# An LSTM recurrence with residual: forget gate first, one scan for the new cell state, six gate banks

### Which function is being tuned?

```python
xW = einsum('ntd,dk->ntk', x, Wx) + b          # x (8, 256, 256), Wx (256, 1024)
def step(carry, xw_t):
    prev_h, prev_c = carry
    a = xw_t + prev_h @ Wh                     # Wh (256, 1024)
    i = sigmoid(a[:, :H]); f = sigmoid(a[:, H:2*H])
    o = sigmoid(a[:, 2*H:3*H]); g = tanh(a[:, 3*H:])
    next_c = f * prev_c + i * g
    next_h = o * tanh(next_c)
    return (next_h, next_c), next_h
out = x + hs                                   # h0 = cond, c0 = 0
```

### Which lines change?

- The order of work on TensorE within a step is f, then i and g of half 0, f of half 1, then i and g of half 1, then o of half 0 and o of half 1. Each has its own semaphore. The second h half is waited for after four groups of matmuls in place of five.
- The gates lie in six PSUM banks, each used in every step: f, i with g, and o, for each half. The seed of a step is two copies of 48 elements: banks 0 to 2 in the middle of the step before, banks 3 to 5 at its end.
- ScalarE uses Sigmoid for i, f, o, and also for g with its input doubled; the five activations of a step become eight smaller ones, half by half.
- f*c is one multiply. The new c is one scan of 24 elements, which runs through three entries for each batch column: s = g', then s = 2s - 1, then s = i*s + f*c. The second add into SBUF is gone.
- The output gate uses matmuls of 64 columns of weights in place of 32; the one of half 1 with h's first half takes only those columns of the window that are not being overwritten.
- The loop counters of TensorE's waits count in steps, so most waits add a constant.

```diff
--- before.py
+++ after.py
 
     LEAD = 2
     FIRST = BLOCK + LEAD
-    STEP = 3 * 3 * N
+
+    BANKS = 6
+    STEP = 2 * BANKS * N
     assert D == HID and NC == 2 and T % BLOCK == 0
 
-
-    AT = {I: 0, F: 1, G: 2}
-
-    GAIN = {I: 2.0, F: 2.0, O: 2.0, G: 4.0}
+    PLACE = {(F, 0): 0, (I, 0): 2, (G, 0): 3, (F, 1): 4, (I, 1): 6, (G, 1): 7, (O, 0): 8, (O, 1): 10}
+
+    GAIN = {I: 1.0, F: 1.0, O: 1.0, G: 2.0}
 
     H_AT = NC * P
...
         h = sb("h", [P, NC, BODY, N])
         hist = sb("hist", [P, NC, BLOCK, N])
-        gates = sb("gates", [P, 2, NC, 4 * N])
-        tanh_o = sb("tanh_o", [P, NC, N])
-        products = sb("products", [P, NC, 2 * N])
+        f_gate = sb("f_gate", [P, NC, N])
+        o_gate = sb("o_gate", [P, NC, N])
+
+        scan = sb("scan", [P, NC, 2, 3 * N])
+        states = sb("states", [P, NC, 3 * N])
         tanh_c = sb("tanh_c", [P, NC, N])
...
         proj_ps = pb("proj_ps")
         turn_ps = pb("turn_ps")
 
-        def preact(t, part, count):
+        def preact(t, bank, count):
             at = N * ((t - 1) % BODY)
-            return gates_ps[:, t % 2, part, 0:3 * W].rearrange("p (g w) -> p g w", w=W)[:, 0:count, at:at + N]
-
-        def c_ps(t, c):
-            return gates_ps[:, t % 2, c, 3 * W:3 * W + N]
+            return gates_ps[:, bank, 0:2 * W].rearrange("p (g w) -> p g w", w=W)[:, 0:count, at:at + N]
+
+        def scan_by(c):
+            return scan[:, c, 0, :].rearrange("p (n e) -> p e n", e=3)
+
+        def scan_add(c):
+            return scan[:, c, 1, :].rearrange("p (n e) -> p e n", e=3)
+
+        def i_and_g(c):
+            flat = scan[:, c, :, :].rearrange("p k e -> p (k e)")
+            return flat[:, 2:2 + 2 * (3 * N - 2)].rearrange("p (g e) -> p g e", g=2)[:, :, 0:3 * N - 2:3]
+
+        def c_of(c):
+            return states[:, c, :].rearrange("p (n e) -> p e n", e=3)[:, 2, :]
...
-            def seed(t):
+            def seed(t, banks, done):
 
                 if t < LEAD:
-                    act.wait_ge(xproj_ready, NM)
+                    act.wait_ge(xproj_ready, BLOCK)
                 elif (t - LEAD) % BLOCK == 0:
-                    act.wait_ge(xproj_ready, NM * ((t - LEAD) // BLOCK + 1))
+                    act.wait_ge(xproj_ready, BLOCK * ((t - LEAD) // BLOCK + 1))
                 at = N * ((t - 1) % BODY)
-                nc.scalar.copy(gates_ps[:, t % 2, :, 0:3 * W].rearrange("p r (g w) -> p r g w", w=W)[:, :, :, at:at + N],
-                               projected(t).rearrange("p (r g n) -> p r g n", r=3, g=3)).then_inc(gates_seeded, 1)
+                places = projected(t).rearrange("p (r g n) -> p r g n", g=2, n=N)
+                nc.scalar.copy(gates_ps[:, banks, 0:2 * W].rearrange("p r (g w) -> p r g w", w=W)[:, :, :, at:at + N],
+                               places[:, banks, :, :]).then_inc(done, 1)
...
+            early, late = slice(0, 3), slice(3, BANKS)
+
+            def forget(t, c):
+                act.wait_ge(f_done[c], t + 1)
+                nc.scalar.activation(f_gate[:, c:c + 1, :], preact(t, 2 * c, 1), ACT.Sigmoid).then_inc(f_ready[c], 1)
+
+            def enter(t, c):
+                act.wait_ge(ig_done[c], t + 1)
+                nc.scalar.activation(i_and_g(c), preact(t, 2 * c + 1, 2), ACT.Sigmoid).then_inc(ig_ready[c], 1)
+
+            def output(t, c):
+                act.wait_ge(o_done[c], t + 1)
+                nc.scalar.activation(o_gate[:, c:c + 1, :], preact(t, 4 + c, 1), ACT.Sigmoid)
+
+            def cell(t, c):
+                act.wait_ge(c_ready[c], t + 1)
+                nc.scalar.activation(tanh_c[:, c, :], c_of(c), ACT.Tanh).then_inc(tanh_c_done[c], 1)
+
+            seed(0, early, early_seeded)
+            seed(0, late, late_seeded)
             for t in range(T):
-                if t + 1 < T:
-                    seed(t + 1)
                 if t and t % BODY == 0:
                     keep_h(t // BODY - 1)
-                for c in range(NC):
-                    act.wait_ge(ifg_done[c], t + 1)
-                    nc.scalar.activation(gates[:, t % 2, c, 0:3 * N].rearrange("p (g n) -> p g n", n=N), preact(t, c, 3),
-                                         ACT.Tanh, scale=0.25).then_inc(tanh_done[c], 1)
-                act.wait_ge(o_done, t + 1)
-                nc.scalar.activation(tanh_o[:, :, :], preact(t, 2, NC), ACT.Tanh, scale=0.25)
-                for c in range(NC):
-                    act.wait_ge(c_ready[c], t + 1)
-                    nc.scalar.activation(tanh_c[:, c, :], c_ps(t, c), ACT.Tanh, scale=0.5).then_inc(tanh_c_done[c], 1)
+                forget(t, 0)
+                enter(t, 0)
+                forget(t, 1)
+                if t + 1 < T:
+                    seed(t + 1, early, early_seeded)
+                enter(t, 1)
+                output(t, 0)
+                cell(t, 0)
+                output(t, 1)
+                cell(t, 1)
+                if t + 1 < T:
+                    seed(t + 1, late, late_seeded)
...
             def step(t):
-                def multiply(c):
-                    g = gates[:, t % 2, c, :]
-                    dve.wait_ge(tanh_done[c], t + 1)
-                    nc.vector.scalar_tensor_tensor(out=products[:, c, :], in0=g[:, 0:2 * N], scalar=1.0,
-                                                   in1=g[:, 2 * N:4 * N], op0=ALU.add, op1=ALU.mult
-                                                   ).then_inc(products_done[c], 1)
+                def keep(c):
+                    dve.wait_ge(f_ready[c], t + 1)
+                    nc.vector.tensor_tensor(scan_add(c)[:, 2, :], f_gate[:, c, :], c_of(c), ALU.mult).then_inc(fc_ready[c], 1)
 
                 def new_c(c):
-                    dve.wait_ge(products_done[c], t + 1)
-                    add_up(c, c_ps(t, c)).then_inc(c_ready[c], 1)
-
-                def keep_c(c):
-                    add_up(c, gates[:, (t + 1) % 2, c, 3 * N:4 * N]).then_inc(c_kept, 1)
+                    for ready in ((fc_ready, ig_ready), (ig_ready, fc_ready))[c]:
+                        dve.wait_ge(ready[c], t + 1)
+                    nc.vector.tensor_tensor_scan(states[:, c, :], scan[:, c, 0, :], scan[:, c, 1, :], 0.0, ALU.mult, ALU.add
+                                                 ).then_inc(c_ready[c], 1)
 
                 def hidden(c):
                     dve.wait_ge(tanh_c_done[c], t + 1)
-                    nc.vector.scalar_tensor_tensor(out=h[:, c, t % BODY, :], in0=tanh_o[:, c, :], scalar=1.0,
-                                                   in1=tanh_c[:, c, :], op0=ALU.add, op1=ALU.mult
-                                                   ).then_inc(h_ready[c], 1)
-
-                multiply(0)
+                    nc.vector.tensor_tensor(h[:, c, t % BODY, :], o_gate[:, c, :], tanh_c[:, c, :], ALU.mult
+                                            ).then_inc(h_ready[c], 1)
+
+                keep(0)
                 new_c(0)
-                multiply(1)
-                keep_c(0)
+                keep(1)
                 new_c(1)
                 hidden(0)
-                keep_c(1)
                 hidden(1)
...
-            def recur(s, c, part, q, to, third):
-                for j in range(NJ):
-                    col = HID * q + P * to + U * j
-                    last = nc.tensor.matmul(gates_ps[U * j:U * (j + 1), s % 2, part, W * third:W * (third + 1)],
-                                            wh[:, c, col:col + U], h[:, c, :, :].rearrange("p t n -> p (t n)"),
+            def recur(c, q, to, width=U, z0=0, z1=BODY):
+                bank, at = PLACE[q, to] // 2, W * (PLACE[q, to] % 2) + N * z0
+                for j in range(P // width):
+                    col = HID * q + P * to + width * j
+                    last = nc.tensor.matmul(gates_ps[width * j:width * (j + 1), bank, at:at + N * (z1 - z0)],
+                                            wh[:, c, col:col + width], h[:, c, z0:z1, :].rearrange("p t n -> p (t n)"),
                                             start=False, stop=(c == NC - 1), skip_group_check=True)
                 return last
 
-            def step(k, turn, s):
-                t = BLOCK * k + BODY * turn + s
-                pe.wait_ge(gates_seeded, t + 1)
-                pe.wait_ge(h_ready[0], t + 1)
-                for q in (I, F, G):
-                    recur(s, 0, 0, q, 0, AT[q])
-                for q in (I, F):
-                    recur(s, 0, 1, q, 1, AT[q])
-                pe.wait_ge(h_ready[1], t + 1)
-                for q in (I, F, G):
-                    last = recur(s, 1, 0, q, 0, AT[q])
-                last.then_inc(ifg_done[0], 1)
-                recur(s, 0, 1, G, 1, AT[G])
-                for q in (I, F, G):
-                    last = recur(s, 1, 1, q, 1, AT[q])
-                last.then_inc(ifg_done[1], 1)
+            def step(t0, t, s):
+                pe.wait_ge(h_ready[0], t + (s + 1))
+                pe.wait_ge(early_seeded, t + (s + 1))
+                for q in (F, I, G):
```

(129 more changed lines are left out.)

### What did one profiled run look like?

One profiled execution on the slowest core, in us unless ns is written; L12 is line 12 of the kernel. 1 busy time (PEld: TensorE's weight loads), 2 busy tenths in 40 slices (PEclk: granted clock), 3 DMA queues, 4 the chain that ended last, 5 costly groups with the idle time before them and its releaser, 6 DMA issues.

```text
span 546.2 us, 72152 instructions
## 1 busy us (share of the span) xinstructions
PE 476.9 (87%) x33419; PEld 416.6 (76%) x33419; DVE 312.9 (57%) x2239; ACT 255.2 (47%) x1600; POOL 0.7 (0%) x6
## 2 busy tenths in 40 slices
PE   8688888988888888888898888888988898889886
PEld 7577777777777777777777777777777777777775
DVE  1455556556565565656556565565556555655655
ACT  0145444444544454444544454455454544444443
POOL 0000000000000000000000000000000000000000
PEclk8779999999999999999999999999999999999999
DMA  8311111111111111111111111111111111111110
GB/s 257 105 35 34 41 39 44 44 35 39 43 44 43 29 53 34 43 40 43 44 33 53 31 44 44 41 43 34 46 41 39 43 35 48 34 43 43 38 43 22
DMA packets 44673, 25.76 MB, mean 47 GB/s; under 512 B 4972, under 2 KB 44124, under 8 KB 44636
## 3 DMA queue, kind: packets, MB, share of 16 engines
q1 hardware_dynamic: 44204, 23.85, 15.5%
q10 hardware_dynamic: 432, 1.57, 0.8%
HBM read 23.31 MB, written 2.10 MB: 47 GB/s over the span
## 4 chain that ended last, share of the span: by engine, by line
PE 56%; DVE 25%; issue 10%; ACT 7%; DMA 1%; SPq 0%; DVEq 0%
PE gates_ps L340 46%; DVE gates_ps L246 9%; DVE products L253 8%; PE proj_ps L371 7%; ACT gates L214 6%; DVE h L266 5%; DVE gates L246 2%; DMA b_in<-in_L_cond_b_dram 1%; PE turn_ps L328 1%; PE turn_ps L333 1%; DVE xproj L231 0%; ACT tanh_c L220 0%; PE gates_ps L403 0%; ACT tanh_o L217 0%; PE gates_ps L377 0%
## 5 line engine op out<-in xcount | busy, mean ns | idle before, releaser
L340 PEld LDWEIGHTS gates_ps<-h,wh 128*32 128x32 f32 x32768 | 320.9, 109 | 93.6 <-issue 79.5
L340 PE MATMUL gates_ps<-h,wh 128*32 128x32 f32 x32768 | 342.9, 199 | 50.7 <-DVE h L266 40.5
L253 DVE SCALAR_TENSOR_TENSOR products<-gates 128x16 f32<-128x16 f32 x512 | 89.2, 174 | 199.6 <-ACT gates L214 199.3
L214 ACT ACTIVATE gates<-gates_ps 128x24 f32<-128x24 f32 x512 | 97.6, 191 | 208.4 <-PE gates_ps L340 184.7
L371 PE MATMUL proj_ps<-xT,wx_piece 128*128 128x128 f32 x512 | 125.6, 328 | 10.4 <-issue 10.3
L220 ACT ACTIVATE tanh_c<-gates_ps 128x8 f32<-128x8 f32 x512 | 88.9, 175 | 23.2
L371 PEld LDWEIGHTS proj_ps<-xT,wx_piece 128*128 128x128 f32 x512 | 76.9, 189 | 26.4 <-issue 17.2
L246 DVE SCALAR_TENSOR_TENSOR gates_ps<-products 128x8 f32<-128x8 f32 x512 | 89.4, 175 | 8.8
L266 DVE SCALAR_TENSOR_TENSOR h<-tanh_o,tanh_c 128x8 f32<-128x8 f32 x512 | 85.4, 167 | 8.8 <-ACT tanh_c L220 0.7
L246 DVE SCALAR_TENSOR_TENSOR gates<-products 128x8 f32<-128x8 f32 x512 | 81.2, 159 | 0.0
L217 ACT ACTIVATE tanh_o<-gates_ps 128x16 f32<-128x16 f32 x256 | 46.9, 183 | 28.2 <-PE gates_ps L340 3.5
(11 more groups left out here) (41 smaller groups left out, 27.3 us busy)
## 6 DMA issues: line engine op xcount, KB each, us to landing
wx_piece<-in_L_cond_Wx_dram SPq DMA_DIRECT2D x256, 64.0 KB, 1.9
y<-in_x_dram SPq DMA_DIRECT2D x15, 128.0 KB
out_dram<-y SPq DMA_DIRECT2D x15, 128.0 KB
x_rows<-in_x_dram SPq DMA_DIRECT2D x14, 128.0 KB
wx<-in_L_cond_Wx_dram ACTq DMA_DIRECT2D x2, 512.0 KB, 4.6
wh<-in_L_cond_Wh_dram ACTq DMA_DIRECT2D x1, 512.0 KB, 6.7
wh<-in_L_cond_Wh_dram SPq DMA_DIRECT2D x1, 512.0 KB, 6.9
x_rows<-in_x_dram SPq DMA_DIRECT2D x3, 112.0 KB
```

Source lines behind the costliest of these rows:

```text
L214: nc.scalar.activation(gates[:, t % 2, c, 0:3 * N].rearrange("p (g n) -> p g n", n=N), preact(t, c, 3), ACT.Tanh, scale=0.25).then_inc(tan ...
L253: nc.vector.scalar_tensor_tensor(out=products[:, c, :], in0=g[:, 0:2 * N], scalar=1.0, in1=g[:, 2 * N:4 * N], op0=ALU.add, op1=ALU.mult).t ...
L340: last = nc.tensor.matmul(gates_ps[U * j:U * (j + 1), s % 2, part, W * third:W * (third + 1)], wh[:, c, col:col + U], h[:, c, :, :].rearra ...
```

### How fast was the old version?

| | |
|---|---|
| time, median of 3 runs | 546.03 us (545.91 to 547.79) |
| profiled execution: time / span | 548.15 us / 546.2 us |
| granted TensorE clock, mean | 0.983 of full speed |
| busy: TensorE matmul / VectorE / ScalarE | 476.9 / 312.9 / 255.2 us (87% / 57% / 47%) |
| recurrent matmuls (32-column tiles) | 32,768 records, mean 199 ns of one |
| projection matmuls (128x128) | 512 records, mean 328 ns of one |
| seeds (128x72 copy on ScalarE) | 254, mean 226 ns |
| new c, 128x8 on VectorE | 512, mean 175 ns |

### Faster or slower?

Change in run time: +1.7%.

| | before | after |
|---|---|---|
| time, median | 546.16 us (545.91 to 547.79, 4 runs) | 554.9 us (553.5 to 560.09, 4 runs) |
| profiled execution: time / span | 548.15 / 546.2 us | 555.1 / 553.3 us |
| granted TensorE clock | 0.983 | 0.985 |

The ratio is 1.017, with a 95% interval of 1.010 to 1.024: the changed kernel is slower. The granted clock is nearly the same in both, so the difference is not the clock's.

What follows compares the result with a forecast made beforehand. TensorE and the loop through h bound a step almost equally; afterwards TensorE limits at 1.84 us. Saving 0.19 us over 256 steps is 49 us, about 10 given back: 546 - 40 = 506 us, range 482 to 534.

Steps and rivals of the forecast that it cites:

- the term for the output gate on TensorE: Output gate's wide matmuls on TensorE: 0.16 us a step if priced like narrow records, 0.43 us if over twice that.
- the extra change of tile width: Added switch of tile width might pause TensorE; with other costs adding 0.1 us a step, about 570 us; slower 0.08.
- the loop through h: Step's cycle from h through matmuls, output gate and tanh of c to the next h: 1.97 us, falling to about 1.78.
- the eight wide records ahead of the first half's tanh of c: Only these and 96 narrow records precede that tanh, instead of 128 records: 0.16 to 0.24 us less.
- TensorE becomes the limit: TensorE's matmul work per step, 1.63 to 1.90 us, would bound the changed kernel; taken as 1.84 us with leftover waits.

### Why was the prediction wrong?

The forecast was 506 us (482 to 534) and faster; measured were 554.9 us, slower by 1.7%. The main cause is the output gate's matmuls in tiles of 64 columns: with nothing but them put back to 32 columns, the changed kernel took 521.3 us.

The starts of the records show where a step's time goes (us, medians between 100 and 500 us without the steps that end a block, so that the parts need not add up exactly; the last column is the kernel before with nothing but a wide output gate):

| | before | changed | changed, first output half narrow | changed, all narrow | before, wide output gate |
|---|---|---|---|---|---|
| first to 96th recurrent record (f, i, g) | 0.817 | 0.885 | 0.878 | 0.914 | 0.824 |
| 96th (behind it the output gate) to the projection | 0.440 | 0.714 | 0.648 | 0.442 | 0.714 |
| within the projection | 0.209 | 0.213 | 0.213 | 0.213 | 0.213 |
| on to the next step's first matmul | 0.511 | 0.205 | 0.205 | 0.319 | 0.501 |
| one step | 1.975 | 2.018 | 1.944 | 1.874 | 2.253 |
| first matmul to the first half's tanh of c | 1.458 | 1.558 | 1.378 | 1.415 | 1.735 |
| start of h's first half to the next step's first matmul | 0.314 | 0.224 | 0.329 | 0.222 | 0.314 |

- **What failed: the term for the output gate on TensorE.** The forecast gave it 0.16 to 0.43 us a step, worked out from the narrow records' 10.2 ns, and nothing for the extra change of tile width, which it named only as a way to lose. The trace shows 0.44 us from the first to the last of the 16 wide records, 0.126 us between the last narrow and the first wide start, and 0.153 us on to the projection: 0.71 us, where the 32 narrow records took 0.44 us with their steps. That is 0.27 us more. The 96 records of the other gates took 0.07 us more as well (0.885 against 0.817); the order, the waits and the banks all changed there, and no run separates them. Together this is 0.34 us, and the idle time that TensorE lost was 0.511 - 0.205 = 0.31 us. The step grew from 1.975 to 2.018 us, 0.04 us; by the times it was 8.7/256 = 0.03 us.
- **The same records also stand in the loop through h.** The forecast counted the eight wide records ahead of the first half's tanh of c as 8 to 16 narrow ones, 0.08 to 0.16 us, and had that tanh start 0.16 to 0.24 us earlier. From the last narrow start the change of width took 0.126 us and the eight, first to last start, 0.203 us, together 0.33 us, and the tanh started 0.10 us later than before (1.558 against 1.458). With the first output half narrow it started 0.08 us earlier (1.378).
- **The two parts of the price.** With only the first output half narrow again the kernel took 537.5 us, so eight wide records cost 17.4/256 = 0.068 us more than the 16 narrow ones in their place, 0.14 us a step for all. The rest, 0.13 us, is the change of width; by the starts it is 0.126 + 0.153 us in place of one change of 0.13. The Trainium skill's page "TensorEngine Tiling (Array Packing)", section Key Properties, says that changing the tiling mode, not just the tile, drains TensorE; the 0.126 us at each change from 32 to 64 columns agree with it. That TensorE was empty in between is not shown, since the profile's records last 0.2 us and their ends are modelled.
- **The added price as such.** The kernel before, with the wide output gate as its only change, took 607.5 us against 548.5 us, 0.23 us a step (0.28 us by the median step). There it delayed the tanh in the loop through h; in the changed kernel it filled TensorE as well.
- **What held: TensorE becomes the limit.** The forecast had the limit at 1.84 us a step by TensorE; that it limits was right and the size was not, 2.018 us by the starts of the records. TensorE went from 87% to 98% busy.
- **What held in direction only: the loop through h gets shorter.** The forecast put it at 1.78 us. In the changed kernel it was no shorter than TensorE's 2.02 us, because of the wide records in it. With narrow tiles, where it shows, the step is 1.874 us (1.92 us on average, block ends included), with 0.18 us of waiting for h. So without the wide tiles the rest of the change gave 27 us (521.3 against 548.5). This gain has little to do with the new order or the scan: h's first half starts 1.651 us after the step's first matmul, against 1.661 before. What became shorter is the way from there to the next step's first matmul, 0.222 us against 0.314, that is 0.09 of the 0.10 us. Before, the wait for h was a semaphore instruction of its own (0.051 us) ahead of the first weight load, which itself waited for the seeds; in the changed kernel the two waits have traded places, and the load itself waits for h. The critical chain of one step shows it (start us, us, what), in the kernel before and in the changed kernel with all tiles narrow:

```profile
303.10 0.15 DVE h L266
303.25 0.14 issue
303.38 0.77 PE gates_ps L340 x49
```

```profile
306.00 0.16 DVE h L290
306.16 0.04 issue
306.20 1.31 PE gates_ps L365 x85
```

The forecast had no term for this, and no run has the traded waits alone, so the 0.09 us are read from the traces and not shown by an experiment.

- **Fewer columns gave nothing.** One matmul group of the output gate streams 8, 16 or 24 columns instead of 32, and its pairs of records are 58 ns apart like the others.

### What carries over to other kernels?

Count matmuls in time by shape, not by number: before you merge narrow tiles into wider ones, find the spacing of records of each width, and add the pause of each change of width in the loop. If an engine is at 87% and the change removes its idle time, whatever it adds on that engine comes out of the gain one for one, here 0.34 us of a 2 us step against 0.31 us of idle time. A part that saves instructions is worth timing alone; here one part hid the 5% that the rest had gained. And where several waits stand ahead of one instruction, look in the trace at which of them is an instruction of its own; the traces here suggest that it should not be the one that comes last.

### What did the runs show of the hardware?

- Float32 records of 128x32 tiles, in a row of four tiles, start 8.6 to 9.3 ns apart on average (96 of them in 0.817 to 0.885 us); records of 128x64 tiles start 29 ns apart (pairs 58 ns apart), whether they stream 8, 16, 24 or 32 columns. The Trainium skill says on its page "TensorEngine Tiling (Array Packing)", section Instruction Overhead, that a matmul with a free dimension of 1 has the same latency as one of 60. The equal spacing of 8 and 32 columns agrees with it; the records' own durations, 203 and 223 ns, do not.
- Each change of tile width shows a gap in the starts: 0.126 us from 32 to 64 columns, 0.153 us from 64 to 128, 0.126 to 0.132 us from 32 to 128 where nothing else was waited for. In the changed kernel the first two replace the last.
- Records last about 0.2 us and overlap, so the busy share hides short waits: the changed kernel with a narrow output gate shows TensorE busy for 240.88 of 250 us, and in the same trace its weight loads wait for h for 0.18 us a step.
- A wait that is a semaphore instruction of its own in the weight loads' queue took 0.051 us, and the next load started 0.077 us after that instruction did. From the start of the operation waited for to the first matmul passed 0.314 us with it and 0.222 us where the load itself carried the wait.
